# The head of a Fourier-operator kernel: fc1 in nine steps for four pairs of images instead of twelve, and one PSUM bank for fc2 instead of two

**Profile.** One profiled execution on the slowest core, in us unless ns is written; L12 is line 12 of the kernel. 1 busy time (PEld: TensorE's weight loads), 2 busy tenths in 40 slices (PEclk: granted clock), 3 DMA queues, 4 the chain that ended last, 5 costly groups with the idle time before them and its releaser, 6 DMA issues.

```text
span 1910.0 us, 151310 instructions
## 1 busy us (share of the span) xinstructions
PE 1702.1 (89%) x68738; PEld 1320.2 (69%) x68738; DVE 1083.7 (57%) x1709; ACT 1055.4 (55%) x1932; POOL 492.0 (26%) x661
## 2 busy tenths in 40 slices
PE   7799989997999899979997999799999994877695
PEld 5688879996888789978886899688865552333242
DVE  4466655554666545556664455466640006999658
ACT  3477764444777534447775444377778775233312
POOL 6233335002333150023331500133320001455100
PEclk9799989998999889989998999899989998999798
DMA  5355576663999966639999566299985550000000
GB/s 114 99 191 192 193 262 224 239 242 116 351 356 355 324 212 235 242 135 351 352 354 317 201 240 242 108 341 355 354 324 214 215 213 0 1 0 0 0 1 22
DMA packets 92567, 395.71 MB, mean 207 GB/s; under 512 B 29776, under 2 KB 46288, under 8 KB 46544
## 3 DMA queue, kind: packets, MB, share of 16 engines
q1 hardware_dynamic: 74064, 260.43, 39.5%
q10 hardware_dynamic: 18432, 134.23, 18.1%
HBM read 256.21 MB, written 138.41 MB: 207 GB/s over the span
## 4 chain that ended last, share of the span: by engine, by line
PE 77%; DVE 11%; issue 6%; DMA 3%; ACT 2%; POOL 0%; DVEq 0%; ACTq 0%; SPq 0%; POOLq 0%
PE ps_p L120 33%; PE ps_q L120 29%; PE ps_q L368 5%; DVE z_buf L961 4%; PE ps_q L531 3%; PE ps_p L531 3%; DMA xt_scratch<-px_buf 2%; DVE px_buf L958 2%; PE ps_p L873 1%; PE ps_p L835 1%; ACT px_buf L470 1%; DVE px_buf L1022 1%; PE ps_q L149 0%; DMA px_buf<-xt_scratch 0%; DVE px_buf L1012 0%
## 5 line engine op out<-in xcount | busy, mean ns | idle before, releaser
L401 DVE COPY z_buf<-ps_q 128x512 f32<-128x512 f32 x384 | 242.4, 685 | 222.7 <-PE ps_q L120 222.7
L346 POOL COPY t_in<-modes 128x200 f32 (+1 forms) x264 | 134.3, 541 | 899.4 <-PE ps_q L368 509.7
L379 DVE COPY yt<-ps_q 64x320 f32<-64x320 f32 x528 | 255.2, 483 | 97.8 <-PE ps_q L368 92.3
L120 PE MATMUL ps_q<-tabs,yt 64*40 64x64 f32 x16384 | 269.7, 222 | 26.0 <-issue 11.6
L470 ACT ACTIVATE px_buf<-ps_p 128x512 f32<-128x512 f32 x512 | 264.6, 603 | 38.9 <-PE ps_p L120 35.7
L120 PE MATMUL ps_p<-tabs,z_buf 40*64 40x64 f32 x16384 | 272.7, 221 | 9.7 <-issue 9.7
L379 ACT COPY yt<-ps_q 64x320 f32<-64x320 f32 x528 | 222.6, 422 | 105.7 <-PE ps_q L368 101.2
L120 PEld LDWEIGHTS ps_q<-tabs,yt 64*40 64x40 f32 x16384 | 253.1, 117 | 33.5 <-issue 33.5
L120 PEld LDWEIGHTS ps_p<-tabs,z_buf 40*64 40x64 f32 x16384 | 254.4, 136 | 19.0 <-issue 10.4
L368 PEld LDWEIGHTS ps_q<-tabs,t_in 64*128 64x128 f32 x2640 | 97.4, 142 | 123.6 <-issue 123.6
L120 PE MATMUL ps_p<-tabs,px_buf 64*64 64x40 f32 x8064 | 141.3, 233 | 13.7 <-issue 13.7
(11 more groups left out here) (213 smaller groups left out, 2417.5 us busy)
## 6 DMA issues: line engine op xcount, KB each, us to landing
px_buf<-xt_scratch SPq DMA_DIRECT2D x182, 1024.0 KB, 6.0
xt_scratch<-px_buf ACTq DMA_DIRECT2D x128, 1024.0 KB, 4.8
z_buf<-xt_scratch SPq DMA_DIRECT2D x48, 1024.0 KB, 5.9
w_raw<-in_sw SPq DMA_DIRECT2D x16, 400.0 KB, 10.8
px_buf<-in_x SPq DMA_DIRECT2D x4, 768.0 KB, 9.0
xr_scratch<-z_buf SPq DMA_DIRECT2D x2, 768.0 KB, 7.9
xr_scratch<-g_b SPq DMA_DIRECT2D x2, 768.0 KB, 8.8
z_buf<-xr_scratch SPq DMA_DIRECT2D x64, 24.0 KB
```

The costliest lines, as they stand in the source:

```text
L120: return pe.matmul(*a, skip_group_check=True, **k)
L346: nc.gpsimd.tensor_copy(turned[:, 0, :, :, r], src[:, :, :, r]).then_inc(s["t_in_ready"], 1)
L379: last = copy(dst[:, :, v].rearrange("p o (r x) -> p o r x", r=2), src[:, 16 * e:16 * e + 16, :, 0:KEPT // 2])
L401: return copy(z_px.rearrange("p (w o) -> p w o", o=CH)[:, :, c:c + 8], SLOT[half][e].rearrange("p (w o) -> p w o", o=8))
```

**Old kernel.**

| what | value |
|---|---|
| median of three runs | 1911.51 us (1905.98 to 1920.87) |
| profiled execution | 1911.79 us, span 1910.0 us |
| TensorE busy, share of the span | 1702.1 us, 89% |
| ScalarE busy, share of the span | 1055.4 us, 55% |
| mean granted TensorE clock | 0.947 |
| the head (fc1 and fc2 of 32 pairs) | 1418.3 to about 1582 us of the span |
| in the head, 1480 to 1540 us | TensorE 60.0 us busy, ScalarE 48.3, clock 1.00, DMA 210 GB/s |
| gelu on 1024 and on 1536 columns | 1.11 and 1.53 us |

**Computes.**

```python
for sw, cw, cb in layers:
    x1 = _spectral_conv(x, sw)
    x2 = jnp.einsum('bchw,oc->bohw', x, cw) + cb[None, :, None, None]
    x = _gelu(x1 + x2)
x = jnp.transpose(x, (0, 2, 3, 1))
x = _gelu(x @ fc1_w + fc1_b)        # the head: fc1
return (x @ fc2_w + fc2_b)[..., 0]  # the head: fc2
```

**Modification.** Four pairs now make a body (`r`, with pair `m` in it), and their 32 fills are cut into nine steps of 4, 3, 4, 3, 4, 3, 4, 3 and 4, across the bounds of the pairs: a step of four uses all of `ps_p`, a step of three the first three banks of `ps_q`. The bank left over, the last of `ps_q`, takes fc2 of every pair. The halves of fc2 are placed behind steps 1, 2, 4, 5, 6, 7 and 8. A step that holds fills of two pairs gets one gelu for each. The load of a buffer waits for the step with the last fill of the pair in it.

```diff
@@ -639,90 +639,103 @@
 
         HEAD_LOADS = 3 * (QUADS + 1)
 
-        FILLS = ((0, 3), (3, 3), (6, 2))
-        FC1_BANKS, FC2_BANK = (Q_BANK, P_BANK), (Q_BANK[3], P_BANK[3])
-
-        def fc1_step(q, p, n):
-            return 6 * q + 3 * p + n
-
-        def load_head(sp, q, p):
-
-            if first(q):
+        FILLS = ((0, 4), (4, 3), (7, 4), (11, 3), (14, 4), (18, 3), (21, 4), (25, 3), (28, 4))
+        STEPS, BODIES = len(FILLS), PAIRS // 4
+        FILLED = [max(n for n, (at, fills) in enumerate(FILLS) if at < 8 * m + 8) + 1 for m in range(4)]
+        FC1_BANKS, FC2_BANK = (P_BANK, Q_BANK), Q_BANK[3]
+
+        def load_head(sp, r, m):
+
+            q, p = 2 * r + m // 2, m % 2
+            if m < 2 and first(r):
                 sp.wait_ge(s["pe_e"], pe_step(LAST - 1, QUADS, 3))
             else:
-                sp.wait_ge(s["pe_f"], fc1_step(q - 1, p, 2) + 1)
+                sp.wait_ge(s["pe_f"], STEPS * (r if m >= 2 else r - 1) + FILLED[(m + 2) % 4])
             sp.wait_ge(s[f"xt_store{p}"], 16 * (QUADS * LAST + q + 1))
-            sp.dma_start(xt_b[p], xt_dram[:, 2 * q + p, :]).then_inc(s[f"xb_load{p}"], 16)
-
-        def pe_fc1(pe, q, p, n):
-
-            reached(pe, "f_act", fc1_step(q, p, n) - 1)
-            if n == 0:
-                pe.wait_ge(s[f"xb_load{p}"], 16 * (HEAD_LOADS + q + 1))
-            settle(pe)
+            sp.dma_start(xt_b[p], xt_dram[:, 4 * r + m, :]).then_inc(s[f"xb_load{p}"], 16)
+
+        def pe_fc1(pe, r, n):
+
+            reached(pe, "f_act", STEPS * r + (n - 1 if n else 0))
             at, fills = FILLS[n]
             for f in range(at, at + fills):
-                dh, a = f // 4, f % 4
+                if f % 8 == 0:
+                    pe.wait_ge(s[f"xb_load{f // 8 % 2}"], 16 * (HEAD_LOADS + 2 * r + f // 16 + 1))
+            settle(pe)
+            for f in range(at, at + fills):
+                p, dh, a = f // 8 % 2, f % 8 // 4, f % 4
                 for x in range(2):
                     c = 512 * (2 * dh + x)
-                    last = mm(pe, FC1_BANKS[(3 * p + n) % 2][f - at][64 * x:64 * x + 64, :],
-                              fc1[32 * a:32 * a + 32, :], xt_b[p][32 * a:32 * a + 32, c:c + 512],
-                              start=True, stop=True)
+                    last = mm(pe, FC1_BANKS[n % 2][f - at][64 * x:64 * x + 64, :], fc1[32 * a:32 * a + 32, :],
+                              xt_b[p][32 * a:32 * a + 32, c:c + 512], start=True, stop=True)
             last.then_inc(s["pe_f"], 1)
 
-        def pe_fc2(pe, q, p, dh):
-
-            pe.wait_ge(s["f_act"], fc1_step(q, p, 2) + 1)
+        def pe_fc2(pe, r, m, dh):
+
+            p = m % 2
             if dh == 0:
-                reached(pe, "h_evac", 2 * q + p - 1)
-            settle(pe)
+                pe.wait_ge(s["f_act"], STEPS * r + FILLED[m])
+                reached(pe, "h_evac", 4 * r + m)
+                settle(pe)
             for u in range(4 * dh, 4 * dh + 4):
                 for g in range(4):
-                    last = mm(pe, FC2_BANK[p][32 * g:32 * g + 32, 0:128], fc2[:, 32 * u:32 * u + 32],
+                    last = mm(pe, FC2_BANK[32 * g:32 * g + 32, 0:128], fc2[:, 32 * u:32 * u + 32],
                               g_fc[p][:, 512 * u + 128 * g:512 * u + 128 * g + 128], start=(u == 0), stop=(u == 7))
             if dh:
                 last.then_inc(s["pe_h"], 1)
 
-        def pe_head_round(pe, q):
-
-            for p in range(2):
-                pe_fc1(pe, q, p, 0)
-                pe_fc1(pe, q, p, 1)
-                behind = (q, 0) if p else (None if first(q) else (q - 1, 1))
-                if behind:
-                    pe_fc2(pe, *behind, 0)
-                pe_fc1(pe, q, p, 2)
-                if behind:
-                    pe_fc2(pe, *behind, 1)
+        def pe_head_body(pe, r):
+
+            pe_fc1(pe, r, 0)
+            pe_fc1(pe, r, 1)
+            if not first(r):
+                pe_fc2(pe, r - 1, 3, 0)
+            pe_fc1(pe, r, 2)
+            if not first(r):
+                pe_fc2(pe, r - 1, 3, 1)
+            pe_fc1(pe, r, 3)
+            for m in range(2):
+                for dh in range(2):
+                    pe_fc1(pe, r, 4 + 2 * m + dh)
+                    pe_fc2(pe, r, m, dh)
+            pe_fc1(pe, r, 8)
+            pe_fc2(pe, r, 2, 0)
+            pe_fc2(pe, r, 2, 1)
 
         def pe_head(pe):
 
             pe.wait_ge(s["s3_dve"], TURNS * 4)
             pe.wait_ge(s["s3_act"], TURNS * 4)
             pe.wait_ge(s["x_ready"], X0 + 128 * 4)
-            pe_head_round(pe, 0)
-            with pe.Fori(1, QUADS) as q:
-                pe_head_round(pe, q)
+            pe_head_body(pe, 0)
+            with pe.Fori(1, BODIES) as r:
+                pe_head_body(pe, r)
             for dh in range(2):
-                pe_fc2(pe, QUADS - 1, 1, dh)
-
-        def act_fc1(act, q):
-
-            for p in range(2):
-                for n, (at, fills) in enumerate(FILLS):
-                    act.wait_ge(s["pe_f"], fc1_step(q, p, n) + 1)
-                    if n == 0:
-                        reached(act, "pe_h", 2 * q + p - 1)
-                    src = (ps_q, ps_p)[(3 * p + n) % 2]
-                    nc.scalar.activation(g_fc[p][:, 512 * at:512 * (at + fills)], src[:, 0:512 * fills], ACT.Gelu,
-                                         bias=fc1_b[:, 0:1]).then_inc(s["f_act"], 1)
+                pe_fc2(pe, BODIES - 1, 3, dh)
+
+        def act_fc1(act, r):
+
+            for n, (at, fills) in enumerate(FILLS):
+                act.wait_ge(s["pe_f"], STEPS * r + n + 1)
+                src = (ps_p, ps_q)[n % 2]
+                f = at
+                while f < at + fills:
+                    m, end = f // 8, min(at + fills, 8 * (f // 8) + 8)
+                    if f % 8 == 0:
+                        reached(act, "pe_h", 4 * r + m - 1)
+                    c = 512 * (f % 8)
+                    last = nc.scalar.activation(g_fc[m % 2][:, c:c + 512 * (end - f)],
+                                                src[:, 512 * (f - at):512 * (end - at)], ACT.Gelu,
+                                                bias=fc1_b[:, 0:1])
+                    f = end
+                last.then_inc(s["f_act"], 1)
 
         def dve_head_out(dve, q, p):
 
             dve.wait_ge(s["pe_h"], 2 * q + p + 1)
             at = 128 * (2 * q + p)
             dst = h_t[:, at:at + 128] if isinstance(at, int) else h_t[:, bass.ds(at, 128)]
-            nc.vector.tensor_scalar(dst, FC2_BANK[p][:, 0:128], h_bias[:, 0:1], None, ALU.add).then_inc(s["h_evac"], 1)
+            nc.vector.tensor_scalar(dst, FC2_BANK[:, 0:128], h_bias[:, 0:1], None, ALU.add).then_inc(s["h_evac"], 1)
 
         def view(buf, at, n=HALF):
             return buf[:, at:at + n]
...
@@ -1259,12 +1272,13 @@
                             load_back(sp, l, q, p, 2 * q + p)
                     for p in range(2):
                         load_back(sp, l, QUADS, p, None)
-            for p in range(2):
-                load_head(sp, 0, p)
-            load_tail(sp)
-            with sp.Fori(1, QUADS) as q:
-                for p in range(2):
-                    load_head(sp, q, p)
+            for m in range(4):
+                load_head(sp, 0, m)
+                if m == 1:
+                    load_tail(sp)
+            with sp.Fori(1, BODIES) as r:
+                for m in range(4):
+                    load_head(sp, r, m)
             load_bias_rows(sp)
             tail_store(sp)
...
-            with act.Fori(1, QUADS) as q:
-                act_fc1(act, q)
+            with act.Fori(1, BODIES) as r:
+                act_fc1(act, r)
```

**Effect.** New time over old: 1.0231, so slower.

The changed kernel took 1955.68 us (median of four runs, 1953.61 to 1958.44) against 1909.84 for the kernel before: a ratio of 1.0231, 95% interval 1.0185 to 1.0277. It is slower, by 46 us.

What follows compares the result with a forecast made beforehand. TensorE sets the head's pace, with late loads now on its path: eight bodies cost 24 us more load-bound, 39 with a clock fall in each; most having it gives 34 us more, 1944 us, range 1929 to 1968.

Steps and rivals of the forecast that it cites:

- a step costs about 1 us however many fills it has: Head, TensorE: a step takes about 1 us with two or three fills, since its tiles lie side by side.
- nine are cheaper than twelve: Head: nine steps instead of twelve save some 3 us in four pairs; about 1.5 is given back.
- some 18.1 had been forecast for TensorE alone: Body time in us if loads landed inside their 2 to 3 us; the kernel would then take about 1899 us.
- the time for a load shrinks to 2.0 and 3.0 us: Loads of pairs 2 and 3: TensorE waits 3.0 us ahead of step 4 and 2.0 ahead of step 6.
- the wait costs the clock: Head: load waits can drop the granted clock to 0.50, with steps 4 to 6 at half speed in most bodies.
- The price of the fall: Slow-clock spell in a body: about 24.5 us instead of 22.6 load-bound; over eight bodies 39 us more instead of 24.
- a small wait where two bodies meet: Wait for the gelu between bodies, as both use ps_p; with less overlap between four-fill steps it gives back about 1.5 us.
- the 6.2 us from the end of step 6 to the next step 0: Last term of the load-bound body of 22.6 us: 6.2 us.
- the 4.2 of steps 0 to 2: First term of the load-bound body of 22.6 us: 4.2 us for steps 0 to 2.
- the 24.5 forecast for loads and clock together: Body time in us with load waits and one slow-clock spell, the second load then covered; 39 us more over eight bodies.

**Why the prediction was right in the outcome and short by 12 us.**

The main cause of the 46 us is that the loads of the head came onto TensorE's path. There were two load buffers before and after. A pair's buffer is free when its last fill has been read, and the next load into it takes 4.8 us to land (median). Before, it had half of an fc2 and the whole other pair, 5.9 us, to do so. After, the steps run on across pairs and leave the third pair of a body half of an fc2 and one step, 2.0 us, so that TensorE stands for some 3.1 us ahead of step 4; the fourth pair has a further half of fc2, 3.0 us, and TensorE stands for 1.3 to 1.6 us ahead of step 6, where the gelu is done about as late as the load. With four load buffers and nothing else altered the changed kernel went from 1955.7 to 1927.7 us; with the gelu buffers doubled as well, the two load buffers made the difference between 1904.7 and 1946.5 us. So the late loads, with the fall of the clock that came with them, cost 28 to 42 us, depending on what else waits.

Point by point (steps are counted from 0):

- That a step costs about 1 us however many fills it has, and that nine are cheaper than twelve, held. A step of four took 1.12 us as a row and 1.05 from its start to the next; with four buffers of both kinds a body took 18.70 us, where some 18.1 had been forecast for TensorE alone, and the kernel 1904.7 us against 1911.8 for the kernel before, run beside it. The gain is real and small, 0.4% (interval 0.2 to 0.6%).
- That the time for a load shrinks to 2.0 and 3.0 us, with waits of 3.0 and 2.0, held for step 4, with 3.15 us. Ahead of step 6 the wait was 2.08 us only where eight more matmuls in the wait of step 4 kept the clock up; in the changed kernel the load ended the wait in three bodies of eight, after 1.53 to 1.58 us, and a gelu in five, after 1.32 to 1.34.
- That the wait costs the clock held in its happening. In the changed kernel the granted clock fell from 1.00 to 0.50 (2.4 to 1.2 GHz) once in every body: in the wait of about 3 us ahead of step 4 in four; within step 4 or right behind it in three; and in the first body already in step 3, behind waits of 2.76 us ahead of step 0 and 1.42 ahead of step 2. Step 4 took some 2.02 us in five of eight. The Trainium skill, "TensorE: Matmul & The Clock Gate", section "HAM oscillation — how this bites in real kernels", tells of a kernel in which each wait for a DMA makes the next tile start at the low clock; this trace agrees in those five bodies, with 2.02 us for a step that takes 1.12 otherwise, while in the other three step 4 began at full clock. The price of the fall was put at 1.9 us in a body that has it, some 10 us in the sum. With eight more matmuls in the wait, which kept the clock up in most bodies, the stretch from the start of step 4 to that of step 6 took some 0.9 us less than in six of the eight bodies of the changed kernel and 2.0 less than in the other two, which makes about 9 us as an estimate; but the whole kernel took 1955.9 us, the same as without them, so its time does not show the price. (At the start of the head of the kernel before, which the prediction took as its example, finer stretches of the trace show the clock at 0.50 until 1429.1 us, not 1428.6; the sum does not hang on it.)
- The step that was mis-sized is the gelu. It was given only a small wait where two bodies meet, in the 6.2 us from the end of step 6 to the next step 0 and the 4.2 of steps 0 to 2. Those took 7.4 (1541.34 to 1548.72) and 4.7 us (1548.72 to 1553.46). The prediction had looked at the PSUM banks that gelu frees, not at the buffers that it fills: a step that holds the first fill of a pair can't finish its gelu until fc2 of the pair two back is done, and the new placement has that fc2 end three pieces of work behind steps 4 and 6. With four gelu buffers alone the first of the two stretches took 6.4 us, as good as forecast, a body 24.3 us, almost the 24.5 forecast for loads and clock together, and the kernel 1946.5 us, close to the 1944 forecast. The wait for the gelu buffers is thus 9 us of the 12 by which the forecast fell short. Once the loads are out of the way it is worth more: 23 us, from 1927.7 to 1904.7. The second stretch stayed at 4.7 us with four gelu buffers; of its 0.5 us above the forecast some 0.2 are the slow first step that is named at the end, and the rest stays open.

**What to carry to other kernels.**

When work is merged across the items of a double buffer, count for each buffer the time from its last reader to its next first reader, and set it against the time that the refill takes to land: here 5.9 us became 2.0 against 4.8 for the load, which outweighed three saved steps of 1 us. Do this for every buffer on the way, those that a stage fills as much as those that it frees. If memory lies idle at that stage, make the buffers deeper in the same change; the saving of the new steps came out only when both pairs of buffers had become four.

**What the runs showed of the hardware that was not expected.**

- The clock doesn't fall at the same wait each time: with eight more matmuls in the wait ahead of step 4, a wait of 2.07 us ahead of step 6 was followed by a stretch at 0.57, while behind one of 2.08 us in an earlier body it stayed at 1.00.
- The first step of a body took 1.24 to 1.38 us in most bodies at a clock of 1.00 instead of 1.12, with slower weight loads (0.50 us for its 16 instead of 0.27 in the changed kernel). It stands where the loop begins anew. In the kernel with eight more matmuls ahead of step 4 it took 1.12 us in every body of the loop, so the loop alone does not make it slow; the cause was not tried.
